# Turning and shifting the embeddings of a CIN layer: from TensorE matmuls to a VectorE transpose and a DRAM scratch

### What does this kernel compute?

```python
e = stack([tbl_f[ids[:, f]] for f in range(32)], axis=1)      # (B=1024, F=32, D=32), float32

def _cin_forward(x0, filters):                                 # filters: (1024, 128), (4096, 128)
    prev, outs = x0, []
    for W in filters:
        z = jnp.einsum('bhd,bmd->bhmd', x0, prev).reshape(b, h * m, d)
        cur = relu(jnp.einsum('bpd,pn->bnd', z, W[0]))
        prev = cur; outs.append(cur)
    return jnp.sum(jnp.concatenate(outs, axis=1), axis=-1)     # (B, 256)

h = concatenate([z, dense_ctx], axis=1)                        # (B, 272)
h = maximum(h @ W_top1 + b_top1, 0); h = maximum(h @ W_top2 + b_top2, 0)
y = h @ W_top3
```

### What does the change do?

VectorE transposes the gathered rows of a block in 32x32 pieces (`columns`), and SyncE's queue writes them to a scratch in DRAM, fields as rows, the 32 fields twice in succession. Six DMAs read them back: the base (the 32 fields four times), four shifted groups (`rot`), and the rows of the fifth product. The fifth product is made once per tile in the row layout, with its two halves, and turned with the rest. ScalarE copies the base from SBUF into a PSUM bank, and the products read `rot` from SBUF and the base from that bank. The 128 batch columns of the first layer stand in another order (quarter, d, row), which ScalarE undoes when it copies the result. TensorE's selection and turn matmuls and the copies around them are gone.

```diff
+            def rows_from(slot, first, copies, step, count):
+
+                return bass.AP(turned.tensor, (slot * TURNED + first) * COLS,
+                               [[step, copies], [COLS, F], [1, count]])
+
+            def write_columns(k, slot):
+
+                sp.wait_ge(columns_made, k + 1)
+                for n in range(3):
+                    sp.dma_start(rows_from(slot, F * n, 4, P, P), columns[:, slot, n // 2, :]).then_inc(turned_out, 16)
+
+            def read_columns(k, slot):
+
+                sp.wait_ge(turned_out, 48 * (k + 1))
+                wait_count(sp, pair_used, 3 * (k - 1))
+                sp.dma_start(last_hl[:, slot, :].bitcast(F32), rows_from(slot, 2 * F, 2, 0, COLS)).then_inc(last_in[slot], 16)
+                wait_count(sp, paired, 4 * k)
+                sp.dma_start(base[:], rows_from(slot, 0, 4, 0, COLS)).then_inc(base_in, 16)
+                for a in range(4):
+                    sp.dma_start(rot[:, a, :], rows_from(slot, 4 * a, 4, COLS, COLS)).then_inc(rot_in[a], 16)
+
+            for k in range(BLOCKS):
+                write_columns(k, k % 2)
+                read_columns(k, k % 2)
...
                     if q == ACT_AT["base_2"] and has(i, inner, 2):
-                        act.wait_ge(base_made, i + 3)
-                        wait_count(act, paired, 5 * (i + 2))
-                        act.activation(base[:], bank[:, TURN, :], ACT.Copy).then_inc(base_ready, 1)
-                    if q == ACT_AT["last_high_1"] and has(i, inner, 1):
-                        act.wait_ge(paired, 5 * (i + 1) + 5)
-                        act.activation(last_hl[:], pair_z[:, 0, :], ACT.Copy).then_inc(pair_hi_ready, 1)
-                    if q == ACT_AT["rows_high_3"] and has(i, inner, 3):
+                        act.wait_ge(base_in, 16 * (i + 3))
+                        wait_count(act, paired, 4 * (i + 2))
+                        act.activation(bank[:, BASE, :], base[:], ACT.Copy).then_inc(base_ready, 1)
...
-                        act.activation(split_rows[:, :, 0:F],
-                                       rows[:, tile3 % 2, :, d0:d0 + DQ].rearrange("p f d -> p d f"),
-                                       ACT.Copy).then_inc(staged_hi, 1)
...
-                        act.activation(cur[:, 1 - r % 2, :], bank[:, ACC1, :], ACT.Relu).then_inc(cur_ready, 1)
+                        act.activation(cur[:, 1 - r % 2, :].rearrange("p (d q b) -> p q d b", d=DQ, q=4), by_column,
+                                       ACT.Relu).then_inc(cur_ready, 1)
...
-                    if q == ACT_AT["x_pair_3"] and has(i, inner, 3):
-                        act.wait_ge(turned, i + 4)
-                        wait_count(act, rotated, 5 * (i + 3))
-                        act.activation(x_pair[:], bank[:, TURN, :], ACT.Copy).then_inc(x_pair_ready, 1)
...
-                    dve.tensor_tensor(pair_z[:, a % 4, :], bank[:, ROT + (r + ahead + a) % 2, :], base[:], ALU.mult
-                                      ).then_inc(paired, 1)
+                    dve.tensor_tensor(pair_z[:, a, :], rot[:, a, :], bank[:, BASE, :], ALU.mult).then_inc(paired, 1)
+
+            def fifth_product(i, r, inner):
+
+                if has(i, inner, 3) and (r + 3) % PER_TILE == 0:
...
+                    dve.tensor_tensor(fifth[:], rows[:, tile3 % 2, 0:HALF_F, :], rows[:, tile3 % 2, HALF_F:F, :],
+                                      ALU.mult).then_inc(fifth_made, 1)
...
+            def turn_rows(i, r, inner):
+
+                if has(i, inner, 3):
...
+                    wait_count(dve, turned_out, 48 * (i + 2))
+                    dve.transpose(columns[:, (r + 3) % 2].rearrange("p h (d b) -> p h d b", d=DQ),
+                                  rows[:, tile3 % 2, :, d0:d0 + DQ].rearrange("p (h f) d -> p h d f", h=2)
+                                  ).then_inc(columns_made, 1)
...
-            def last_low(i, inner):
...
-                    if q == DVE_AT["multiply_1"]:
-                        pair_mul(i, r, inner, 1, 4)
...
-                        dve.tensor_tensor(split_rows[:, :, F:2 * F],
...
-            def rotate(i, inner, a, parity):
-
-                if has(i, inner, 2):
-                    wait_count(pe, paired, 5 * (i + 2) + a - 1)
-                    pe.matmul(bank[:, ROT + (parity + a) % 2, :], sel[:, SEL_ROT + a, :], x_pair[:],
-                              start=True, stop=True).then_inc(rotated, 1)
...
-                            mm = pe.matmul(bank[:, TURN, P * d:P * d + P], split_rows[:, d, :], ident[:],
-                                           start=True, stop=True)
-                        mm.then_inc(turned, 1)
-                    if q == PE_AT["base_3"] and has(i, inner, 3):
-                        pe.wait_ge(x_pair_ready, i + 4)
-                        pe.matmul(bank[:, TURN, :], sel[:, SEL_BASE, :], x_pair[:], start=True, stop=True
-                                  ).then_inc(base_made, 1)
```

More of the change, by code:

```diff
@@ L44 @@
 H1, H2 = 512, 256
[L48 to L51, removed]
+PE_AT = {"pairs_1": (1, 3, 5, 7, 7)}
+ACT_AT = {"fifth_high_3": 5, "rows_3": 6, "base_2": 2, "pair_high_2": (11, 15), "cur_1": 8, "cur_high_1": 10}
+DVE_AT = {"fifth_3": 3, "fifth_low_3": 8, "turn_3": 9, "multiply_2": (6, 7, 11, 12), "pair_low_2": 15,
           "halve": (8, 2), "join": 4, "sum": 5, "fold": 15}
 POOL_AT = {"sum": 0, "pair_low_1": 0, "cur_low_1": 12, "cur_sum_1": 15, "gather": (2, 6, 10, 13)}
-SEL_BASE, SEL_ROT = 0, 1
-N_SEL = 6
+TURNED = 3 * F
+HALF_F = F // 2
 def wait_count(engine, semaphore, count):
@@ L74, in build_program @@
         ids_now = sb("ids_now", [P, 2, F], I32)
-        rows = sb("rows", [P, 2, F, D])
-        split_rows = sb("split_rows", [P, DQ, P], F32R)
-        x_pair = sb("x_pair", [P, COLS], F32R)
+        rows = sb("rows", [P, 2, 2 * F, D])
+        fifth = sb("fifth", [P, HALF_F, D])
+        columns = sb("columns", [P, 2, 2, P])
         x_rows = sb("x_rows", [P, 8, F, DQ])
         base = sb("base", [P, COLS])
+        rot = sb("rot", [P, 4, COLS])
         pair_z = sb("pair_z", [P, 4, COLS])
@@ L82, in build_program @@
         pair_lo = sb("pair_lo", [P, 4, COLS], F32R)
-        last_hl = sb("last_hl", [P, COLS], F32R)
+        last_hl = sb("last_hl", [64, 2, COLS], F32R)
         cur = sb("cur", [P, 2, COLS])
@@ L101, in build_program @@
         w2_l = sb("w2_l", [P, F, N], F32R)
-        sel = sb("sel", [P, N_SEL, P], F32R)
-        ident = sb("ident", [P, P], F32R)
+        ident = sb("ident", [P, P])
         b1_sb = sb("b1_sb", [P, H1 // P])
@@ L110, in build_program @@
         wt2_sb = sb("wt2_sb", [P, 4, H2])
-        ns, n1 = N_SEL * P, 5 * N
+        n1 = 5 * N
         w2_raw = work[:, 0:F * N].rearrange("p (c n) -> p c n", n=N)
         at = F * N
[L115 to L118, removed]
+        w1a_raw = work[:, at:at + n1].rearrange("p (c n) -> p c n", n=N)
+        w1b_raw = work[:, at + n1:at + 2 * n1].rearrange("p (c n) -> p c n", n=N)
         scaled = work[:].rearrange("p (a g n) -> p a g n", a=DQ, g=GROUPS)
@@ L138, in build_program @@
         gathered = [sem("gathered_even"), sem("gathered_odd")]
[L139 to L142, removed]
+        fifth_made, fifth_hi, fifth_lo = sem("fifth_made"), sem("fifth_hi"), sem("fifth_lo")
+        columns_made, turned_out, x_rows_ready = sem("columns_made"), sem("turned_out"), sem("x_rows_ready")
+        base_in, rot_in, last_in, base_ready = sem("base_in"), [sem(f"rot{a}_in") for a in range(4)], [sem("last_even_in"), sem("last_odd_in")], sem("base_ready")
+        paired = sem("paired")
         pair_hi_ready = sem("pair_hi_ready")
-        pair_lo_ready = [sem("pair_lo0_ready"), sem("pair_lo1_ready"), sem("pair_lo2_ready")]
+        pair_lo_ready = [sem("pair_lo0_ready"), sem("pair_lo1_ready")]
         pair_used = sem("pair_used")
@@ L312, in scale_group @@
                         act.wait_ge(w2_lo, 2)
-                        act.wait_ge(w1_ready, 3)
+                        act.wait_ge(w1_ready, 2)
                     act.wait_ge(x_rows_ready, i + 1)
@@ L329, in step @@
                     if q == ACT_AT["base_2"] and has(i, inner, 2):
-                        act.wait_ge(base_made, i + 3)
-                        wait_count(act, paired, 5 * (i + 2))
-                        act.activation(base[:], bank[:, TURN, :], ACT.Copy).then_inc(base_ready, 1)
-                    if q == ACT_AT["last_high_1"] and has(i, inner, 1):
-                        act.wait_ge(paired, 5 * (i + 1) + 5)
-                        act.activation(last_hl[:], pair_z[:, 0, :], ACT.Copy).then_inc(pair_hi_ready, 1)
-                    if q == ACT_AT["rows_high_3"] and has(i, inner, 3):
+                        act.wait_ge(base_in, 16 * (i + 3))
+                        wait_count(act, paired, 4 * (i + 2))
+                        act.activation(bank[:, BASE, :], base[:], ACT.Copy).then_inc(base_ready, 1)
+                    if q == ACT_AT["fifth_high_3"] and has(i, inner, 3) and k3 % PER_TILE == 0:
```

(100 more changed lines are left out.)

51 lines of the change are left out of this document (17 added, 34 removed).

### What did one profiled run look like?

How to read it: one execution, slowest core, us unless ns; L and a number is a source line. 1 busy time by engine, 2 the same in 40 slices (tenths; PEclk the granted TensorE clock), 3 DMA queues, 4 the chain that set the end, 5 groups by cost and what they waited for, 6 DMA issues and landing times.

```text
span 1883.5 us, 34357 instructions
## 1 busy us (share of the span) xinstructions
PE 1780.2 (95%) x7720; PEld 1426.6 (76%) x7720; DVE 1670.8 (89%) x4919; ACT 1455.8 (77%) x4688; POOL 1159.7 (62%) x972
## 2 busy tenths in 40 slices
PE   0899999999999999999999999999999999999998
PEld 0588878888778878887777887878878887888863
DVE  1489989999999999999989999999999999999984
ACT  1788878888788878788778887888878887888760
POOL 7766766676666666666566676666656654544530
PEclk9999999999999999999999999999999999999999
DMA  3244434444344434444344443444444443444440
GB/s 107 50 83 81 82 70 81 81 81 81 70 81 81 81 72 78 81 81 81 72 80 80 77 82 74 80 78 80 80 76 81 81 79 69 80 77 77 80 78 0
DMA packets 46855, 144.27 MB, mean 77 GB/s; under 512 B 8785, under 2 KB 13137, under 8 KB 46578
## 3 DMA queue, kind: packets, MB, share of 16 engines
q0 software_dynamic: 45056, 138.44, 39.1%
q1 hardware_dynamic: 1650, 4.50, 0.7%
HBM read 8.69 MB, written 0.00 MB: 5 GB/s over the span
## 4 chain that ended last, share of the span: by engine, by line
PE 84%; DVE 10%; issue 2%; POOL 2%; ACT 1%; DVEq 0%; DMA 0%; ACTq 0%
PE bank L579 26%; PE bank L581 25%; PE bank L580 25%; DVE pair_lo L426 6%; PE bank L573 4%; DVE chain L455 3%; POOL rows L207 2%; PE bank L685 1%; DVE run L515 1%; ACT work L320 1%; PE bank L597 1%; PE bank L649 1%; PE bank L641 0%; PE bank L639 0%; PE bank L640 0%
## 5 line engine op out<-in xcount | busy, mean ns | idle before, releaser
L320 ACT ACTIVATE work<-bank,x_rows 128x128 f32<-128x128 f32 x4096 | 1168.2, 379 | 297.8 <-PE bank L581 288.6
L455 DVE SCALAR_TENSOR_TENSOR chain<-bank,x_rows,chain 128x128 f32<-128x128 f32 x3072 | 858.9, 341 | 51.5 <-PE bank L581 48.3
L579 PE MATMUL bank<-w_h,cur_h 128*128 128x512 f32 x2048 | 808.5, 395 | 29.5 <-DVE chain L455 23.9
L580 PE MATMUL bank<-w_h,cur_l 128*128 128x512 f32 x2048 | 799.9, 391 | 0.0
L581 PE MATMUL bank<-w_l,cur_h 128*128 128x512 f32 x2048 | 799.8, 391 | 0.0
L232 POOL TENSOR_TENSOR scaled_sum<-work 128x512 f32<-128x512 f32 x256 | 337.0, 1317 | 604.4 <-ACT work L320 477.1
L579 PEld LDWEIGHTS bank<-w_h,cur_h 128*128 128x128 f32 x2048 | 386.4, 189 | 126.1 <-DVE chain L455 36.8
L581 PEld LDWEIGHTS bank<-w_l,cur_h 128*128 128x128 f32 x2048 | 385.9, 188 | 81.8
L580 PEld LDWEIGHTS bank<-w_h,cur_l 128*128 128x128 f32 x2048 | 386.5, 189 | 76.7
L455 DVE SCALAR_TENSOR_TENSOR chain<-bank,x_rows,scaled_sum 128x128 f32<-128x128 f32 x1024 | 286.2, 341 | 69.9 <-PE bank L581 60.3
L207 POOL DMA_INDIRECT rows<-tbl,ids_now x256 | 274.2, 1071 | 62.5 <-issue 59.4
(11 more groups left out here) (65 smaller groups left out, 975.4 us busy)
## 6 DMA issues: line engine op xcount, KB each, us to landing
work<-work POOLq DMA_DIRECT2D x256, 512.0 KB, 4.6
rows<-tbl,ids_now POOLq DMA_INDIRECT x256, 3.1
work<-w SPq DMA_DIRECT2D x1, 2048.0 KB, 10.5
wt_sb<-wt SPq DMA_DIRECT2D x2, 512.0 KB, 9.5
work<-selectors SPq DMA_DIRECT2D x1, 384.0 KB, 3.4
work<-w1a SPq DMA_DIRECT2D x1, 320.0 KB, 4.0
work<-w1b SPq DMA_DIRECT2D x1, 320.0 KB, 5.6
ids_all<-ids SPq DMA_DIRECT2D x1, 128.0 KB, 2.2
```

The lines of the kernel that those rows point to most:

```text
L320: mul = act.activation(scaled[:, d, g, N * j:N * j + N], bank[:, U_SCALED + g % 2, N * j:N * j + N], ACT.Copy, scale=x_rows[:, r % 8, f, d ...
L455: dve.scalar_tensor_tensor(chain[:, d, j, :], bank[:, U_CHAINED + g % 2, N * j:N * j + N], x_rows[:, slot % 8, GROUP * (GROUPS + g) + j, d ...
L579: pe.matmul(acc, wh, hi, start=start, stop=False)
L580: pe.matmul(acc, wl, hi, start=False, stop=False)
```

### How long did it take before?

| | us |
|---|---|
| median of 3 runs | 1890.06 (1883.92 to 1891.6) |
| the profiled execution | 1885.35, span 1883.5 |
| TensorE busy | 1780.2 (95%) |
| VectorE busy | 1670.8 (89%) |
| ScalarE busy | 1455.8 (77%) |
| GpSimd busy | 1159.7 (62%) |
| DMA | 144.27 MB, mean 77 GB/s; the GpSimd queue takes 39.1% of 16 engines |
| granted TensorE clock | 0.995 |
| chain that ended last | TensorE 84%, VectorE 10% |

### Faster or slower?

New time over old: 1.226, so slower.

| | before | after |
|---|---|---|
| median, us | 1890.21 (4 runs) | 2316.61 (4 runs, 2312.1 to 2318.14) |
| ratio | | 1.226, 95% interval 1.2228 to 1.2292 |
| span of the profiled execution, us | 1883.5 | 2316.3 |
| TensorE busy, us | 1780.2 | 1854.9 |
| VectorE busy, us | 1670.8 | 1661.9 |

The account below looks back on a forecast made before the run. TensorE at 24.7 us a block and VectorE, slightly longer at 25.0, were to bound; with 1.5 us of slip, about 26.5 instead of about 28 us. Gaining 92 us in all gave 1800 us, range 1766 to 1848.

Parts of the forecast that it names:

- TensorE sets the pace: Steady part before the change: TensorE bounds, busy 387 of 400 us, VectorE follows with 372; a block about 28 us.
- Ten matmuls a block off TensorE, 1.76 us: TensorE, each block: five rotations, one base selection and four turns go, 1.76 us, or 113 us over 64 blocks.
- VectorE at 25.0 us a block: VectorE, each block: from 26.0 us, less removed work, plus transpose 0.5 and two operations a tile under 0.2 us.
- The added reads cost nothing: DMA, each block: some 1.3 MB read and 0.2 MB written, reads expected hidden within about 16 us.
- A start longer by 3 us: Kernel start: the round trip through DRAM lengthens it by some 3 us.
- The way to a slower kernel that was named: New DMAs collide with ScalarE half's adding DMAs; blocks wait 2 us more than gained, about 1920 us; slower: chance 0.07.

### Why was the prediction wrong?

The forecast was 1800 us, faster, and the kernel took 2316.61 us. The main cause: the change moves some 104 MB more, and the DMAs by which GpSimd adds the groups that ScalarE has scaled (`work<-work`, four in each of the 64 blocks) land after a mean of 7.0 us instead of 4.7 us. GpSimd waits for each landing and sums it before it issues the next, so a block takes about 4 x (landing + 1.44 us): 34.0 us measured instead of 27.5. The same traffic added to the kernel before, into tiles that nothing reads and with the computing unaltered, took it from 1891.0 to 2309.8 us. With GpSimd's wait moved one DMA further back (it issues the next while the last is still in flight) that kernel's blocks returned to 27.64 us with the traffic still there. Its whole time was 2097.65 us only because unread DMAs ran on for 205 us after the computing. Without the traffic the move alone changed nothing (ratio 1.0002).

- "TensorE sets the pace", VectorE close behind: right for the kernel before by its rows, but a block was 27.49 us there and not 28, so TensorE's slack was 1.0 us and not 1.5; and the list of near limits was short by one. GpSimd was busy in only 258 of 400 us, and I did not look at it. Its loop, waits included, needed 24.2 of 27.5 us. A landing could grow only to 27.5 / 4 - 1.44 = 5.4 us before the loop took over, and it grew to 7.0.
- Ten matmuls a block off TensorE, 1.76 us: the matmuls went, the gain never showed. The shortest average block of the changed kernel in any run with all its reads was 31.4 us, so what the relief is worth alone stays open.
- VectorE at 25.0 us a block: measured 302.72 / 400 x 34.0 = 25.7 us. The transpose cost 0.65 us where the estimate was 0.5, and two additions a block of two SBUF inputs (`halves`), put at no change, took 1.26 us each instead of 0.70. Off by little, and without weight.
- The added reads cost nothing, since they go to "queues that are 41% busy" and have 16 us: this is the step that failed. I took the mean share for room. The share rose only from 0.41 to 0.48, but the landings of the adding DMAs rose from a mean of 4.7 to 7.0 us, and GpSimd waited for each of them: 6.5 us more a block. The reads are also 1.44 MB a block and not 1.3, as the sum left out the rows of the fifth product. They were in time for the products only because the block had grown. With GpSimd's wait moved one DMA back the changed kernel still took 2150.5 us. With VectorE's low half of the products made earlier as well, it took 2157.6 us: one burst of reads took 29 us beside the other DMAs, and the next block's base (its unshifted fields) came up to 6.4 us late. That the late data is this second limit is read from the trace alone.
- A start longer by 3 us, for which the prediction showed no row: it was 22.6 us, since each of the first blocks waits for a whole round trip.
- The way to a slower kernel that was named, adding DMAs whose sums come late, was the right mechanism with the wrong size and a chance of 0.07. Its two figures also don't fit each other: 2 us lost net in each of 64 blocks is 128 us, about 2018 us, and not 1920. The blocks lost 6.5 us. That size could have been tried beforehand: if the landing of 4.6 us doubles for two of the four DMAs of a block, GpSimd's loop grows by 9.2 us against a slack of 27.5 - 24.2 = 3.3 us.

The Trainium skill's page "DMA: Bandwidth & Descriptors", section "Issuing engines are not separate DMA queues", says that DMAs started by different engines end up on the same 16 DMA engines and interleave. The traces agree: beside SyncE's reads the median landing of GpSimd's DMAs went from 4.6 to 6.9 us, and 45% of them took over 8 us. By that rule SyncE's new DMAs have no engines of their own.

TensorE's granted clock fell from 0.995 to 0.912 of full speed. After 4.6 us of idling TensorE's groups of three matmuls came 1.3 us apart (1013.94, 1015.22, 1016.50 us), then 0.68 us apart: the levels of 1.2 and 2.4 GHz (granted clock 0.62 from 1013.9 to 1017.7 us, 1.00 from 1018 to 1022 us). GpSimd was still waiting for a landing until 1019.5 us, so the lower clock should cost nothing more here; no run tested that.

### What carries over to other kernels?

Before adding DMA traffic, look for every place where an engine waits for a DMA and then issues the next. Such a loop of landing and work has to be set against the period of the loop that binds; the busy share of its engine and the mean share of the DMA engines both hide it. Here 4 x (4.6 + 1.44) = 24.2 us stood against 27.5 us, and 0.8 us more of landing was all the room there was. Lagging the wait by one more buffer cost nothing here (ratio 1.0002) and took the landing out of the loop, but then the new stream itself must fit into the period: measure its cycle beside the other DMAs (34 us a block), not alone (22.5 us).

### What did the runs show of the hardware?

- The adding DMA of 512 KB lands in 4.6 us in the kernel before and mostly in 8 to 10 us beside a burst of reads; the slow landings are the two of four that meet the burst (9.4 and 8.6 us against 4.6 and 5.5 us in one block).
- SyncE's own issuing slows beside the other DMAs: four reads were issued over 9.8 us in the kernel after (10.4 us with the lag), and over 6.0 us at the end of the kernel with unread traffic, where nothing else ran.
- VectorE's operations with two SBUF inputs stretch while GpSimd works. In one stretch of the changed kernel with GpSimd's wait one DMA further back (start us, us):

```profile
1036.26 0.99 POOL L244 DMA_DIRECT2D work<-work  x1
...
1036.89 2.77 POOL L239 TENSOR_TENSOR pair_lo<-pair_z,pair_hi 128x1024 fp32r<-128x1024 f32 x1
1037.20 3.55 DVE L456 TENSOR_TENSOR pair_lo<-pair_z,pair_hi 128x1024 fp32r<-128x1024 f32 x1
```

  VectorE's low half ends at 1040.75 us, 1.1 us after GpSimd's; undisturbed it takes 1.2 us. All 44 `halves` of the kernel after that took over 0.8 us (of 128) lay over a GpSimd operation. The rows from 900 to 1127 us, before and after:

```profile
L467 DVE TENSOR_TENSOR halves<-chain 128x512 f32<-128x512 f32 x16 | 11.4, 713 | 0.0
...
L490 DVE TENSOR_TENSOR halves<-chain 128x512 f32<-128x512 f32 x13 | 19.9, 1534 | 0.0
```

  The products, with one input in PSUM, stay at a mean of 0.68 us in every run. The Trainium skill's page "GPSIMD Engine Reference", section "Specifications", says that GpSimd shares its SBUF interfaces with VectorE and contends with VectorE instructions that have two SBUF inputs. The rows agree: 3.55 us instead of 1.2 for the low half with two SBUF inputs, no change for the products.
